# First runs, lowest keys and class counts collected beside the convolution instead of at the head of the sort

## The edit

After the last merge of a pair, in the last slot of its second image, VectorE copies from `KS` the first runs of the two blocks and the first key of every run, and counts the keys of the lowest class, into three small tiles that stay in SBUF through the sort phase. The sort phase reduces those instead of reading the blocks; the transfers that read the blocks back and the wait for them move into the way that sorts all keys. The stores of the blocks stay.

```diff
+            def collect(i):
+                runs = KS[:, :].rearrange("p (w q c) -> p w q c", w=2, c=KW)
+                v.wait_ge(sorted_, i + 1)
+                v.tensor_copy(D["first_runs"][:, 2 * i * KW:(2 * i + 2) * KW].rearrange("p (w c) -> p w c", w=2), runs[:, :, 0, :])
+                v.tensor_copy(D["run_lows"][:, 2 * i:2 * i + 2, :], runs[:, :, :, 0])
+                key.did(v.tensor_scalar(K[1][:, :], KS[:, :], CLASS_1, None, ALU.is_lt, ALU.add, accum_out=D["run_counts"][:, i:i + 1]))
...
                         make_keys(b // 2 + 1, {2: 0, 10: 1, 11: 2, 18: 3, 24: 4, 31: 5}[s])
+                    if b > 0 and b % 2 == 1 and s == SLOTS - 1:
+                        collect(b // 2)
...
-            v.wait_ge(blocks_in, 16 * NPART)
             v.wait_ge(consts_in, 64)
...
-            v.tensor_scalar(keys[1 - at][:, :], keys[at][:, :], CLASS_1, None, ALU.is_lt, ALU.add, accum_out=count[:, 0:1])
-            did(v.tensor_reduce(lows[:, :], keys[at][:, :].rearrange("p (b q w) -> p q b w", q=NPART, w=KW)[:, :, :, 0], AXX, ALU.min))
+            v.tensor_reduce(count[:, 0:1], D["run_counts"], AXX, ALU.add)
+            did(v.tensor_reduce(lows[:, :], D["run_lows"].rearrange("p b q -> p q b"), AXX, ALU.min))
...
                         width = NBLOCK * KW
-                        free = keys[1 - at]
-                        rows = Rows([free[:, 0:width], free[:, width:2 * width]], 0, width)
-                        did(v.tensor_copy(rows.buf[0].rearrange("p (b w) -> p b w", w=KW), keys[at][:, :].rearrange("p (b w) -> p b w", w=BW)[:, :, 0:KW]))
+                        rows = Rows([D["first_runs"], keys[1 - at][:, 0:width]], 0, width)
                         k0 = KW.bit_length()
                     else:
+                        v.wait_ge(blocks_in, 16 * NPART)
...
-            for q in range(NPART):
-                sync.dma_start(keys[0][:, :].rearrange("p (b q w) -> p b q w", q=NPART, w=KW)[:, :, q, :],
-                               D["blocks"].rearrange("(q b p w) -> q p b w", q=NPART, b=NBLOCK, w=KW)[q]).then_inc(blocks_in, 16)
...
                 with sync.If(flag[k] < 1):
+                    if way is whole:
+                        for q in range(NPART):
+                            sync.dma_start(keys[0][:, :].rearrange("p (b q w) -> p b q w", q=NPART, w=KW)[:, :, q, :],
+                                           D["blocks"].rearrange("(q b p w) -> q p b w", q=NPART, b=NBLOCK, w=KW)[q]).then_inc(blocks_in, 16)
...
+    with ExitStack() as kept:
+        for name, shape in (("first_runs", [P, NBLOCK * KW]), ("run_lows", [P, NBLOCK, NPART]), ("run_counts", [P, PAIRS])):
+            tile = kept.enter_context(nc.sbuf_tensor("kept_" + name, shape, F32))
+            D[name] = tile[tuple(slice(None) for _ in shape)]
+        phase_conv(nc, D)
+        phase_sort(nc, D)
```

More of the change, by code:

```diff
@@ L2340, in build_program @@
         D[name] = nc.dram_tensor(name, shape, dt, kind="Internal").ap()
-    phase_conv(nc, D)
-    phase_sort(nc, D)
+    with ExitStack() as kept:
[4 more added lines that the diff above has]
+        phase_sort(nc, D)
     phase_ssm(nc, D)
```

## The computation

```python
# layer 0: group norm, then squeeze-excite, attention on 32 of 256 channels, a 256-1024-256 ffn
x = x + conv_ref(_gn(x), ...)                       # (16, 256, 32, 32)
# layer 1: state-space mixer, then mixture of experts gated by a graph attention
t = _to_tokens(x)
t = t + attn_ref(_ln_t(t), ...)
t = t + ffn_ref(_ln_t(t), ..., edge_index)
# in ffn_ref:
src = concatenate([edge_index[0], arange(M)]); dst = concatenate([edge_index[1], arange(M)])
e = leaky_relu(a_src[src] + a_dst[dst], 0.2)
e_max = segment_max(e, dst); ee = exp(e - e_max[dst])
agg = segment_sum(h[src] * (ee / segment_sum(ee, dst)[dst])[:, :, None], dst)
# edge_index: randint(0, 65536), but x_flat has M = 16384 rows: an index
# beyond them is clamped (src) or dropped (dst)
```

## Where the time went without the edit

| | |
|---|---|
| time, median of 3 | 5753.74 us |
| profiled execution, its own time | 5747.47 us |
| its span | 5745.7 us |
| busy: PE, DVE, ACT, POOL | 91%, 68%, 37%, 23% |
| mean granted TensorE clock | 0.953 of full speed |
| convolution phase | up to about 1539 us |
| sort phase | about 1539 to 1963 us |

### Profiler output for the unedited kernel

How to read it: one execution, slowest core, us unless ns; L and a number is a source line. 1 busy time by engine, 2 the same in 40 slices (tenths; PEclk the granted TensorE clock), 3 DMA queues, 4 the chain that set the end, 5 groups by cost and what they waited for, 6 DMA issues and landing times. The chain is left out here.

```text
span 5745.7 us, 60543 instructions
## 1 busy us (share of the span) xinstructions
PE 5223.8 (91%) x20839; PEld 2390.1 (42%) x20839; DVE 3931.1 (68%) x7261; ACT 2130.1 (37%) x3395; POOL 1299.7 (23%) x1066
## 2 busy tenths in 40 slices
PE   5999999999613599999999999599999999999999
PEld 2333333333202444444444444245555555444444
DVE  3666666666489689999999999326666666044566
ACT  2323232332100076666666666133333333232111
POOL 0000000000000001111111111178888880710000
PEclk9999999999855799999999999799999999999999
DMA  4242433310200024433333433211121121216765
GB/s 185 81 172 92 172 117 129 128 41 26 50 0 4 26 89 117 117 118 111 113 113 115 118 114 108 91 48 51 54 58 50 54 60 44 65 47 211 230 223 186
DMA packets 361456, 564.34 MB, mean 98 GB/s; under 512 B 112176, under 2 KB 186644, under 8 KB 360504
## 3 DMA queue, kind: packets, MB, share of 16 engines
q1 hardware_dynamic: 248880, 290.35, 17.0%
q0 software_dynamic: 77696, 200.59, 10.2%
q10 hardware_dynamic: 34568, 69.49, 3.3%
HBM read 312.54 MB, written 247.66 MB: 97 GB/s over the span
## 5 line engine op out<-in xcount | busy, mean ns | idle before, releaser
L2182 PE MATMUL tail_k_h<-tail_X,tail_w 128*128 128x512 f32 x2048 | 914.9, 599 | 19.7 <-DMA tail_T<-t2F 12.4
L1851 POOL DMA_INDIRECT tail_G<-table,tail_src_i x512 | 833.2, 1627 | 186.4 <-issue 154.2
L2293 ACT ACTIVATE tail_H<-tail_k_h,tail_b 128x512 f32<-128x512 f32 x512 | 348.8, 687 | 886.4 <-PE tail_k_h L2182 886.0
L2193 PE MATMUL tail_k_o<-tail_H,tail_w 128*128 128x512 f32 x1472 | 646.7, 592 | 0.0
L1912 DVE TENSOR_TENSOR tail_hot<-tail_lanes,tail_digits 128x16384 bf16<-128x16384 bf16 x48 | 417.2, 8692 | 256.0 <-PE tail_k_counts L2170 234.2
L2182 PEld LDWEIGHTS tail_k_h<-tail_X,tail_w 128*128 128x128 f32 x2048 | 386.0, 192 | 495.7 <-issue 466.3
L404 PE MATMUL conv_pH<-conv_Y,conv_ffn 128*128 128x512 f32 x1024 | 495.9, 616 | 4.4 <-DVE conv_Y L322 2.2
L2193 PEld LDWEIGHTS tail_k_o<-tail_H,tail_w 128*128 128x128 f32 x1472 | 279.7, 190 | 352.1 <-issue 352.1
L550 ACT ACTIVATE conv_H<-conv_pH,conv_ffn_b 128x512 f32<-128x512 f32 x256 | 175.9, 687 | 470.9 <-PE conv_pH L404 470.5
L2284 ACT ACTIVATE tail_YS<-tail_k_o,tail_b_c 128x512 f32<-128x512 f32 x184 | 126.5, 688 | 505.2 <-PE tail_k_o L2193 505.2
L404 PEld LDWEIGHTS conv_pH<-conv_Y,conv_ffn 128*128 128x128 f32 x1024 | 181.1, 191 | 293.5 <-issue 280.7
(11 more groups left out here) (390 smaller groups left out, 8754.9 us busy)
## 6 DMA issues: line engine op xcount, KB each, us to landing
running<-conv_nothing POOLq DMA_DIRECT2D x32, 3072.0 KB, 22.1
ssm_CB<-cumT SPq DMA_DIRECT2D x128, 512.0 KB, 4.9
early<-tail_YS ACTq DMA_DIRECT2D x92, 512.0 KB
tail_YE<-early SPq DMA_DIRECT2D x23, 2048.0 KB, 16.8
ssm_EB<-ecumT SPq DMA_DIRECT2D x224, 128.0 KB, 3.9
tail_ge<-gates SPq DMA_DIRECT2D x23, 1024.0 KB, 8.9
conv_X<-x POOLq DMA_DIRECT2D x16, 1024.0 KB
t<-conv_X SPq DMA_DIRECT2D x16, 1024.0 KB, 4.0
```

The source lines that it names most:

```text
L1851: pool.indirect_dma_start(G[u][:, c, :], None, D["table"], bass.IndirectOffsetOnAxis(ap=src_i[u][:, c:c + 1], axis=0), bounds_check=M - 1, ...
L2182: mm = pe.matmul(k_h[m % 3][:, :], w1[:, x, k, f * P:(f + 1) * P], X[j % 2][:, k, :], start=(k == 0), stop=(k == CH - 1))
L2193: mm = pe.matmul(k_o[o][:, :], w2[:, x, f, o * P:(o + 1) * P], H[x % 2][:, f, :], start=(f == 0), stop=(f == FT - 1))
L2293: act.activation(H[x % 2][:, f, :], k_h[m % 3][:, :], ACT.Gelu, bias=b1[:, x, f:f + 1]).then_inc(M_["gelu_in"], 1)
```

## On the chip

Change in run time: -0.53%.

The changed kernel takes 5725.11 us (median of 6 runs, 5722.51 to 5731.01) against 5754.85 us for the kernel before, run beside it (median of 6, 5750.18 to 5763.73). The ratio is 0.9947, with a 95% interval of 0.9937 to 0.9958: 29.7 us less by the medians (24 to 36 us less by the interval), where 28 us less was forecast.

What follows compares the result with a forecast made beforehand. VectorE alone was taken to carry the exposed sort stage, while TensorE bounds the convolution and hides the added work. 5753.7 - 28.9 + 1 = 5726 us, range 5718 to 5735 us.

Steps and rivals of the forecast that it cites:

- 28 us less: Whole kernel: 28.9 us off the head of the sort, 1 us added back, from 5753.7 to 5726 us.
- the 28.9 us that were forecast for it: Head of the sort stage: read-back wait 19.6 us, count 8.6 us and copy 0.7 us removed together.
- The wait: Head of the sort: without the read-back VectorE waits for the constants only, cast near 1542.6 instead of 1562.20 us, 19.6 us less.
- The count and the copy: Head of the sort: count over 128x8192 becomes an eight-column reduction, 8.6 us less; copy of first runs goes, 0.7 us.
- The work added to the convolution: Convolution, eight times: two small copies and a counting pass, some 1.5 us each, 12 us of VectorE, hidden before a residual.
- The 1 us allowed for pairs with less room: Convolution: 1 us added to the forecast time in case the collection does not fully hide at some pairs.
- A term that wasn't there: Code fetched later than under the old idle time: a few us allowed, not in the sum.
- The way to slower: Convolution: collection delays the residual freeing a PSUM bank, eight TensorE stalls, 60 us less 28.9, about 5785 us; slower: 0.02.
- The 6 us: Convolution, in the slower case: some 6 us more per TensorE stall at the half clock seen in the sort stage.

## Looking back

### Why the prediction was right

**The main cause.** The gain is the head of the sort phase, where VectorE alone carries the chain. Putting back only the read-back of the sorted blocks and VectorE's wait for it made the changed kernel's sort phase 19.7 us longer in the trace and the whole kernel 20 us slower by the ratios to the kernel before (0.9982 against 0.9947; 15 us by the medians, 5740.4 against 5725.1 us). What that kernel still gains on the kernel before is 10 us (5 to 16 us): the count over 128x8192 and the copy of the first runs, which it leaves out too, and which are 9.28 us in the traces. That the forecast of 28 us less came within 2 us of the medians' 29.7 us is in part luck, as the interval of the ratio stands for 24 to 36 us; the 29.13 us by which the sort's head fell in the trace are the firmer test of the 28.9 us that were forecast for it.

**The wait.** Forecast as 19.6 us less: idle time of 22.4 us, less what the constants still need. Measured: 22.40 us became 2.92 us, 19.48 us less. (The forecast put the cast at 1542.6 us, 0.2 us behind the landing of the last constant, with no row for these 0.2 us; without them its rows give 19.8 us. It has VectorE ready at 1539.85 us, where the trace has 1539.80 us; no term uses that.) What made this sum come out is that it asked what would end the wait next; the last constant was issued at 1540.41 us and landed 2.0 us later, and that row fixed the remainder. In the changed kernel it landed 1.9 us after its issue.

**Wait, not traffic.** With the eight loads issued in the same place and not waited for by VectorE, the kernel took 5724.5 us, as much as without them. The Trainium skill, page "DMA: Bandwidth & Descriptors", section "Rules for kernel authors", advises to issue a transfer early, compute, and wait on its semaphore late. The trace agrees: 17.28 us of issuing and 4 MB of reads ran beside the sort, and the time did not move beyond its noise.

**The count and the copy.** Forecast as 8.6 and 0.7 us. From the cast to the first sign flip it was 17.04 us and is 7.76 us: 9.28 us less, the sum of the two.

**The work added to the convolution.** Forecast as some 1.5 us per pair, hidden ahead of a residual (VectorE adds a result of TensorE onto the image) for which VectorE waits on TensorE. Measured: 0.23 + 0.17 + 1.21 + 0.08 us of instructions, partly overlapped, so that the idle time fell by 1.59 us, from 2.09 to 0.50 us, and the residual started when TensorE released it. With the collection alone added to the kernel before, the ratio was 1.0002 (0.9993 to 1.0011). The 1 us allowed for pairs with less room was not needed: all seven pairs inside the stage had 2.07 to 2.11 us.

**A term that wasn't there.** The forecast allowed a few microseconds for code fetched later, once VectorE's long idle time was gone, and left them out of its sum. The idle time of kind "issue" ahead of the sort was 4.68 us before and 4.66 us after, so nothing of that kind showed there, and this step of the prediction failed. The sum without the 1 us for the pairs is 28.9 us; the sort's head fell by 29.13 us and the time by 29.7 us.

**The way to slower.** The forecast's rival was a residual held back by 1.5 us, which frees a PSUM bank late and costs TensorE that time and 6 us more at the half clock. It did not happen. TensorE has slack of its own at that bank: in the changed kernel the second pair's residual ended at 482.72 us and TensorE came to the bank at 485.49 us, 2.8 us later. Even with the counting pass done three times at each pair, so that the second pair's residual was 2.2 us late and ended at 483.80 + 0.75 = 484.55 us, TensorE came at 485.12 us and did not wait for it; its one wait for a residual was 2.2 us in both kernels. The weak link of that rival was that it took the residual's slack on VectorE for TensorE's. The 6 us rested on no row: behind the three waits of 1.5 to 1.7 us that TensorE had in that kernel, the granted clock fell to half behind one only, between 522 and 526 us. That kernel took 5728.9 us, 4 us more by medians, and its new waits are for the transfer of the row maxima. In its trace the late residual delays the store of the image by some 2 us, with it the large transfers that GpSimd issues once that store has landed, and the row maxima come in only when these are nearly done.

### What to carry to other kernels

At a barrier between stages every wait is on the path: read the idle time of the one engine that works there, and ask what ends it once the present releaser is gone; the difference is the gain. If a summary of the data can be taken where the data still lies in SBUF, look for an idle gap ahead of an instruction that waits for another engine, and compare its length with the summary's at every place where it would stand. A transfer that is needed only in a rare branch can be moved into that branch, but the wait is what it cost here; with the transfers issued and not waited for, the kernel took 5724.5 us against 5725.1 us. An instruction that is late by less than the slack of the engine behind it can still cost elsewhere: follow what its result frees, here a store, a buffer and the transfers that refill it.

### What the runs showed beside that

**The counting form is slow.** A plain `tensor_scalar` over 128x1024 f32 in SBUF took 0.75 us (the sign flip), the one that also accumulates took 1.21 us and 0.08 us for reading the accumulator. The page "SBUF — State Buffer" of the Trainium skill, section "Who interferes with whom", says that `tensor_scalar` can use the two-port modes but not in the form that writes out its accumulator. The trace agrees in that the accumulating one is the slower: (1.21 - 0.75) us over 1024 columns are 0.45 ns a column that the plain form saves, and the count over 8192 columns took 8679 ns, 1.06 ns a column. The two also differ in their arithmetic (a multiplication against a comparison and a sum), which no run here takes apart.

**The granted clock fell in stretches that the change does not touch.** Busy time by stretch (PE, PEld, DVE, ACT, POOL, then PEclk, DMA, GB/s), of the kernel before:

```profile
100.00:169.00 69.00, 62.78 (x165) 23.57 (x163) 36.11 (x52) 18.22 (x23) 0.00 (x0) 0.85 0.00 0
885.00:905.00 20.00, 20.00 (x58) 5.39 (x57) 8.11 (x19) 6.64 (x8) 0.00 (x0) 0.92 0.00 1
```

and of the changed kernel, with the same instructions on TensorE:

```profile
100.00:169.00 69.00, 62.79 (x172) 23.09 (x168) 37.67 (x55) 18.21 (x23) 0.00 (x0) 1.00 0.00 0
885.00:905.00 20.00, 20.00 (x62) 5.62 (x60) 7.51 (x17) 8.45 (x11) 0.00 (x0) 1.00 0.00 1
```

The clock was at 1.2 instead of 2.4 GHz for a part of those stretches in one execution and for none in the other, with the same busy time of TensorE. Ahead of the first fall, at 110 us, TensorE had idled 1.19 and 0.70 us, ahead of the second, at 881 us, 2.07 us for the row maxima; in the changed kernel's execution it idled 1.18, 0.69 and 1.80 us at the same places, and the clock did not fall. The convolution of the changed kernel was 5.2 us shorter in these two executions, and the stretches with the two falls hold all of it: its first residual on `pH` started at 168.6 against 167.0 us, 1.6 us, and from the fourth pair's residual to the fifth's, with the second of the two stretches between them, it took 184.8 against 181.2 us, 3.6 us. The state-space phase was 10.6 us longer in the changed kernel's trace; its clock was lower too at both ends (0.78 against 0.80 in the first 137 us, 0.84 against 0.88 in the last 219 us), but how much of the 10.6 us that explains was not taken apart. The tail was 3.0 us longer too. So the whole spans differed by 5.2 + 30.1 - 10.6 - 3.0 = 21.7 us and not by 29.7 us. The kernel before with the collection added had the convolution code of the changed kernel and the longest convolution of all, 1541.3 us. A difference of a few microseconds in a phase whose code did not change is no finding from one trace.
